# Linear attention: both norms from one set of statistics, and an own order of work for its first step

## What was changed

`both_norms_dve` and `both_rstd_act` take the place of the LayerNorm at the end of the experts and of the attention's first RMSNorm: the RMS factor comes from the LayerNorm's variance, `1 / sqrt(var + RMS_EPS * (var + LN_EPS))`, and is applied to `res` minus its mean; `h_tok` is written before `x_tok`. The RMSNorm before the feed-forward part stays as it was. The first step (`s == 0`) has an order of its own on all four engines, with its own bank order and its own event numbers (`FIRST`, `FIRST_SLOTS`), and the work on the gate tables moves from ahead of the loop into it. On GpSimd the copy of `res` into `x_tok` comes after the clearing of the pads. The lines that are taken out ahead of the loop (the same operations as those put into `s == 0`) are left out of the diff here.

```diff
                 "cv20 PT1 A1 cv21 A0 PT0 cv22 cv02 V eq"}
+        FIRST = {
+            "pe_front": "pk0 pk1 pq0 pq1 tkk0 tkk1 pv0 pv1 L1 L0 kk1 kk0 tkq0 tkq1 pv2",
+            "act_front": "xk0 xk1 xq0 xq1 siluk kd0 kd1 xv0 xv1 D1 D0 siluq sqq0 sqq1 xv2 siluv",
+            "pool_front": "pad Dm DX kdc T1",
+            "dve_front": "ck00 ck01 ck02 ck10 ck11 ck12 cq00 cq01 cq02 cq10 cq11 cq12 cc cv00 cv01 cv02 cv10 cv11 cv12 "
+                "PT1 A1 A0 PT0 cv20 cv21 cv22 V eq"}
+        nth_first = {name: n + 1 for members in FIRST.values() for n, name in enumerate(members.split())}
...
             n, per = nth[name]
-            return i * per + n
+            return nth_first[name] if i == 0 and name in nth_first else i * per + n
 
         def after(eng, name, i):
...
+        FIRST_SLOTS = ("pk0 0 xk0, pk1 0 xk1, pq0 0 xq0, pq1 0 xq1, tkk0 0 kd0, tkk1 0 kd1, pv0 0 xv0, pv1 0 xv1, L1 0 D1, "
+                       "L0 0 D0, kk1 0 A1, kk1 0 A1, kk0 0 PT0, kk0 0 PT0, tkq0 0 sqq0, tkq1 0 sqq1, pv2 0 xv2")
         slot, held = {}, []
         for s_ in range(NI + 2):
-            for entry in SLOTS.split(", "):
+            for entry in (SLOTS if s_ else FIRST_SLOTS).split(", "):
                 name, lag, freed = entry.split()
...
-        def rms_act(act, time, src):
+        def rms_act(act, time):
             if time:
                 after(act, "res0", NI - 1)
                 after(act, "res0", NI - 2)
-            for t in range(NT):
-                if time == 0:
-                    act.wait_ge(ln_done, NT * GDN_AT + t + 1)
-                ins = act.activation(g3_sqx[:, :], src[:, t, :], ACT.Square, accum_out=g3_ms[:, t:t + 1])
-                ins.then_inc(rms_sum, 1)
-                act.wait_ge(rms_sum, NT * time + t + 1)
-            act.wait_ge(rms_ms, time + 1)
-            act.activation(g3_ms[:, :], g3_ms[:, :], ACT.Sqrt).then_inc(rms_root, 1)
...
+        def both_norms_dve(dve, layer):
+
+            st = chains["dve"]
+            for t in range(NT):
+                ins = dve.bn_stats(stats[:, t, :], res[:, t, :])
+            st.done(ins)
+            st.wait()
+            for t in range(NT):
+                ins = dve.bn_aggr(mv[:, t, :], stats[:, t, :])
+            st.done(ins)
+            st.wait()
+            st.done(dve.tensor_scalar(rstd[:, :], mv[:, :, 1], LN_EPS, None, ALU.add))
+            st.wait()
+            dve.scalar_tensor_tensor(rms_rstd[:, :], rstd[:, :], RMS_EPS, mv[:, :, 1], ALU.mult, ALU.add)\
+                .then_inc(var_ready, 1)
+            dve.wait_ge(rstd_ready, layer)
+            st.done(dve.reciprocal(rms_rstd[:, :], rms_rstd[:, :]))
+            st.done(dve.reciprocal(rstd[:, :], rstd[:, :]))
+            st.wait()
+            for t in range(NT):
+                dve.tensor_scalar(h_tok[:, t, :], res[:, t, :], mv[:, t, 0:1], rms_rstd[:, t:t + 1],
+                                  ALU.subtract, ALU.mult).then_inc(rms_tok, 1)
+            for t in range(NT):
+                dve.tensor_scalar(x_tok[:, t, :], res[:, t, :], mv[:, t, 0:1], rstd[:, t:t + 1],
+                                  ALU.subtract, ALU.mult).then_inc(ln_done, 1)
+
+        def both_rstd_act(act, layer):
+            act.wait_ge(var_ready, layer)
+            act.activation(rms_rstd[:, :], rms_rstd[:, :], ACT.Sqrt)
+            act.activation(rstd[:, :], rstd[:, :], ACT.Sqrt).then_inc(rstd_ready, 1)
...
+                if s == 0:
+                    for m in range(2):
+                        for c in range(DC):
+                            project(f"pk{m}", m, c)
+                    for t in range(NT):
+                        for c in range(DC):
+                            ins = pe.matmul(bank[0][:, t * 2 * H:(t + 1) * 2 * H], h_T[:, c, t * P:(t + 1) * P],
+                                            g3_ab[:, c, :], start=(c == 0), stop=(c == DC - 1))
+                    ins.then_inc(t3_ab, 1)
+                    for m in range(2):
+                        for c in range(DC):
+                            project(f"pq{m}", 2 + m, c)
+                    pe.wait_ge(t3_g, 1)
+                    g = tabs[:, 0, :, :].rearrange("p t h -> p (t h)")
+                    pe.matmul(bank[1][:, 0:NT * H], upto[:, :], g, start=True, stop=True)
+                    pe.matmul(bank[1][:, NT * H:], below[:, :], g, start=True, stop=True)
+                    for b in range(NB):
+                        r = slice(CK * b, CK * b + CK)
+                        for hh in range(2):
+                            ins = pe.matmul(bank[2 + b][KP * hh:KP * hh + KP, 0:NT * H // 2], ones64[r, :],
+                                            tabs[r, 0, :, hh::2], start=True, stop=True)
+                    ins.then_inc(t3_G, 1)
+                    tok_kq("tkk0", 0, 0)
+                    tok_kq("tkk1", 1, 0)
+                    for m in range(2):
+                        for c in range(DC):
+                            project(f"pv{m}", 4 + m, c)
+                    exponents(1)
+                    exponents(0)
+                    products(1)
+                    products(0)
+                    tok_kq("tkq0", 0, 1)
+                    tok_kq("tkq1", 1, 1)
+                    for c in range(DC):
+                        project("pv2", 6, c)
+                    continue
...
+                if s == 0:
+                    load_exp_ln(act)
+                    act.activation(g3_bias[:, 1, :], g3_bias[:, 1, :], ACT.Exp).then_inc(t3_exp, 1)
+                    spread("xk0", xk, yk, 0, 0)
+                    spread("xk1", xk, yk, 1, 0)
+                    act.wait_ge(t3_ab, 1)
+                    ab = bank[0][:, :].rearrange("p (t n) -> p t n", t=NT)
+                    act.activation(tabs[:, 1, :, :], ab[:, :, H:], ACT.Exp, scale=-1.0).then_inc(t3_exp, 1)
+                    spread("xq0", xq, yq, 0, 2)
+                    spread("xq1", xq, yq, 1, 2)
+                    act.wait_ge(t3_neg, 1)
+                    act.activation(g3_t2[:, :, :], g3_t2[:, :, :], ACT.Exp).then_inc(t3_exp, 1)
+                    act.wait_ge(t3_one, 1)
+                    act.activation(g3_t2[:, :, :], g3_t2[:, :, :], ACT.Ln).then_inc(t3_ln, 1)
+                    after(act, "ck12", i)
+                    silu("siluk", lambda m: kq[i % 2][:, m, :, 0, :, :], yk, 2)
+                    keys(0)
+                    keys(1)
+                    load_exp_ln(act)
+                    act.wait_ge(t3_G, 1)
+                    act.activation(tabs[:, 2:4, :, :].rearrange("p i t h -> p (i t h)"), bank[1][:, :], ACT.Exp)
+                    for b in range(NB):
+                        ins = act.activation(egB[:, b, :, :].rearrange("p t h -> p (t h)"), bank[2 + b][:, 0:NT * H // 2], ACT.Exp)
+                    ins.then_inc(t3_done, 1)
+                    after(act, "pad", i)
+                    spread("xv0", xv, yv, 0, 4)
+                    spread("xv1", xv, yv, 1, 4)
+                    decays(1)
+                    decays(0)
+                    after(act, "cq12", i)
+                    silu("siluq", lambda m: kq[i % 2][:, m, :, 1, :, :], yq, 2)
+                    queries(0)
+                    queries(1)
+                    spread("xv2", xv, yv, 2, 4)
+                    after(act, "cv22", i)
+                    silu("siluv", lambda m: sv[:, m, :, :].rearrange("p c (b t) -> p c b t", b=NB), yv, VC)
+                    continue
...
         def gdn_pool(pool):
             st_ = chains["pool"]
-            pool.wait_ge(rms_tok, NT)
-            pool.wait_ge(res_moved, 16 * 8)
-            pool.tensor_copy(x_tok[:, :, :], res[:, :, :]).then_inc(x_moved, 1)
             pool.wait_ge(rms_blocks, 4)
             for t in (xk, xq):
                 st_.done(pool.memset(t[:, :, :, 0:PAD], 0.0))
             st_.wait()
             pool.sem_inc(g3_cleared, 1)
+            pool.wait_ge(rms_tok, NT)
+            pool.wait_ge(res_moved, 16 * 8)
+            pool.tensor_copy(x_tok[:, :, :], res[:, :, :]).then_inc(x_moved, 1)
...
+                if s == 0:
+                    clear_pad()
+                    mask_decays()
+                    scale_decays()
+                    decays(1)
+                    scale_keys()
+                    after(pool, "gM", 1)
+                    after(pool, "kdc", i)
+                    pairs()
+                    continue
...
+                if s == 0:
+                    dve.wait_ge(g3_cleared, 1)
+                    conv_k(0, 0)
+                    conv_k(0, 1)
+                    conv_k(0, 2)
+                    dve.wait_ge(t3_ab, 1)
+                    ab = bank[0][:, :].rearrange("p (t n) -> p t n", t=NT)
+                    dve.wait_ge(t3_exp, 2)
+                    st_.done(dve.tensor_tensor(g3_t1[:, :, :], ab[:, :, 0:H],
+                                               g3_bias[:, 0, :].unsqueeze(1).to_broadcast([P, NT, H]), ALU.add))
+                    st_.wait()
```

(87 more changed lines are left out.)

## What the kernel has to compute

```python
def _layernorm(x, axis=-1, eps=1e-05):
    m = jnp.mean(x, axis=axis, keepdims=True)
    v = jnp.var(x, axis=axis, keepdims=True)
    return (x - m) / jnp.sqrt(v + eps)
...
def rmsnorm(x, w, eps=EPS):
    return x * jax.lax.rsqrt(jnp.mean(x * x, axis=-1, keepdims=True) + eps) * w
def short_conv(x, w):
    K = w.shape[1]
    xp = jnp.pad(x, ((0, 0), (K - 1, 0), (0, 0)))
    out = sum((xp[:, k:k + x.shape[1], :] * w[:, k] for k in range(K)))
    return jax.nn.silu(out)
...
h = rmsnorm(x, rms1_w)
q = short_conv(h @ Wq, conv_q_w).reshape(b, t, H, DK)
k = short_conv(h @ Wk, conv_k_w).reshape(b, t, H, DK)
v = short_conv(h @ Wv, conv_v_w).reshape(b, t, H, DV)
q, k = (l2norm(q), l2norm(k))
g = -jnp.exp(A_log) * jax.nn.softplus(h @ Wa + dt_bias)
beta = jax.nn.sigmoid(h @ Wb)
o = gated_delta_rule(q, k, v, g, beta)
gate = (h @ Wg).reshape(b, t, H, DV)
o = rmsnorm(o, gnorm_w) * jax.nn.silu(gate)
...
x = _layernorm(x + _L0_ffn_ref(...), axis=-1)
x = _layernorm(x + _L1_attn_ref(...), axis=-1)
```

## Baseline

| What | Value |
|---|---|
| median of 3 runs | 1782.16 us (1778.64 to 1790.74) |
| profiled execution, its own time | 1786.85 us |
| its span in the trace | 1785.1 us |
| mean granted TensorE clock | 0.933 |
| busy: TensorE / weight load / VectorE / ScalarE / GpSimd | 88% / 58% / 66% / 42% / 25% |
| last `res` write of the experts ends, LayerNorm statistics begin | 352.91 us |
| first `level_y` of the second step begins | 421.45 us |
| TensorE busy, 350 to 360 us / 370 to 380 us / 410 to 420 us | 1.85 / 5.12 / 3.99 us of 10 |

### One profiled run, no edit

One profiled execution on the slowest core, in us unless ns is written; L12 is line 12 of the kernel. 1 busy time (PEld: TensorE's weight loads), 2 busy tenths in 40 slices (PEclk: granted clock), 3 DMA queues, 4 the chain that ended last, 5 costly groups with the idle time before them and its releaser, 6 DMA issues.

```text
span 1785.1 us, 65487 instructions
## 1 busy us (share of the span) xinstructions
PE 1571.5 (88%) x29500; PEld 1034.5 (58%) x29500; DVE 1172.0 (66%) x2212; ACT 748.2 (42%) x1390; POOL 445.1 (25%) x404
## 2 busy tenths in 40 slices
PE   7999959867899999899999999999998869988796
PEld 5666635534556665666666666566656644655553
DVE  5888744445877887786787788678768231444268
ACT  3344522253444445354444444434443131333357
POOL 4101000012522532451352344235234020100000
PEclk9899959967999999998999999899998679999899
DMA  3000001110000100000000000001000030000000
GB/s 93 1 2 1 1 18 31 60 56 3 24 12 4 32 12 24 12 12 24 13 12 24 13 12 32 4 12 33 12 4 12 3 90 24 1 1 1 1 1 25
DMA packets 24435, 33.62 MB, mean 19 GB/s; under 512 B 3955, under 2 KB 20323, under 8 KB 24163
## 3 DMA queue, kind: packets, MB, share of 16 engines
q1 hardware_dynamic: 24163, 29.49, 5.5%
HBM read 27.39 MB, written 1.05 MB: 16 GB/s over the span
## 4 chain that ended last, share of the span: by engine, by line
PE 66%; DVE 15%; POOL 8%; issue 7%; ACT 4%; DMA 0%; POOLq 0%; DVEq 0%; ACTq 0%; SPq 0%
PE ps L1205 10%; PE ps L1242 5%; POOL arena L1791 4%; PE ps L1229 4%; PE ps L1354 4%; PE ps L871 3%; PE ps L423 3%; PE ps L1374 3%; DVE arena L1858 3%; PE ps L435 2%; PE ps L1498 2%; DVE arena L1908 2%; PE ps L1283 2%; PE ps L1251 2%; PE ps L388 2%
## 5 line engine op out<-in xcount | busy, mean ns | idle before, releaser
L1858 DVE SCALAR_TENSOR_TENSOR arena<-arena,g_cw 128x512 f32<-128x512 f32 x336 | 328.7, 1017 | 15.5 <-ACT arena L1542 15.5
L1205 PE MATMUL ps<-x_T,g_kqv 128*128 128x512 f32 x448 | 244.6, 650 | 1.9 <-issue 1.3
L1541 ACT ACTIVATE arena<-ps 128x512 f32<-128x512 f32 x112 | 67.0, 598 | 242.6 <-PE ps L1205 239.4
L1242 PEld LDWEIGHTS ps<-arena 32*32 32x32 f32 x8192 | 83.9, 107 | 96.4 <-DVE arena L1918 52.5
L1229 PEld LDWEIGHTS ps<-arena 32*32 32x32 f32 x8192 | 82.3, 108 | 85.6 <-issue 40.7
L1242 PE MATMUL ps<-arena 32*32 32x16 f32 x8192 | 97.1, 182 | 39.1 <-issue 19.7
L1599 ACT ACTIVATE arena<-ps 128x384 f32<-128x384 f32 x80 | 37.6, 491 | 187.4 <-PE ps L1283 187.4
L1229 PE MATMUL ps<-arena 32*32 32x16 f32 x8192 | 93.4, 182 | 16.3 <-DVE arena L1913 7.3
L1354 PE MATMUL ps<-g_wg,x_T 128*128 128x384 f32 x256 | 102.3, 525 | 0.0
L681 DVE TENSOR_REDUCE arena<-ps 128x2 f32<-128x512 f32 x128 | 83.5, 682 | 25.2 <-PE ps L388 25.1
L1205 PEld LDWEIGHTS ps<-x_T,g_kqv 128*128 128x128 f32 x448 | 76.4, 197 | 40.2 <-issue 33.7
(11 more groups left out here) (342 smaller groups left out, 3310.8 us busy)
## 6 DMA issues: line engine op xcount, KB each, us to landing
g_kqv<-in_g_kqv SPq DMA_DIRECT2D x8, 896.0 KB, 4.6
g_wg<-in_g_wg SPq DMA_DIRECT2D x8, 384.0 KB, 3.0
g_wo<-in_g_wo SPq DMA_DIRECT2D x8, 384.0 KB, 3.0
m_wi<-in_m_wi SPq DMA_DIRECT2D x16, 128.0 KB, 2.2
arena<-in_f_w SPq DMA_DIRECT2D x2, 704.0 KB, 5.1
arena<-in_m_wgT SPq DMA_DIRECT2D x8, 176.0 KB
arena<-in_m_wuT SPq DMA_DIRECT2D x8, 176.0 KB
arena<-in_m_wdT SPq DMA_DIRECT2D x8, 176.0 KB
```

The lines of the kernel that those rows point to most:

```text
L1205: ins = pe.matmul(p[:, :], g3_kqv[:, c, blk * P:(blk + 1) * P], h_T[:, c, i % 2 * 512:(i % 2 + 1) * 512] .rearrange("p (c b t) -> p b c t" ...
L1242: ins = pe.matmul(bank[1][r, u * 16:(u + 1) * 16], W_c[r, u, :], Yc[r, u, :], start=True, stop=True)
L1858: dve.scalar_tensor_tensor(y[:, m, :, :], x[:, m, :, tap:tap + S], g3_cw[:, i // 2, w + m, tap:tap + 1], y[:, m, :, :], ALU.mult, ALU.add) ...
```

## A guess before measuring

A chain of short steps over all engines, none full, bounds the 68.5 us stretch; norms 4.4 us less, tables 6 us more, shorter work behind them: second step at 410.5 instead of 421.45, 11 us less, 1771 us, range 1764 to 1779.

## Measured

Run time went down by 0.67%.

The kernel after the change took 1772.68 us in the median of 20 runs (1765.17 to 1787.09). The kernel before, run beside it 20 times, took 1789.49 us (1773.25 to 1803.22). The ratio is 0.9933, with a 95% interval of 0.9907 to 0.9959: 12.0 us less (7.3 to 16.6).

What follows compares the result with a forecast made beforehand.

Steps and rivals of the forecast that it cites:

- The trade: First attention step: gate tables done near 387 instead of 381.1 us, 6 us more, then about 23.5 us to the second step.
- The main cause: GpSimd between mask and key scaling: key factors ready with the tables, so its 16.6 us idle wait goes.
- The norms: Between experts and attention: first scaled tile at about 358.2 instead of 362.58 us, 4.4 us less.
- The way to the other side: First step: ScalarE's evictions and table loads delay the tables to near 402 us; second step at 425.5, kernel 1786 us.

## Afterwards

### Why the prediction was right

**The size.** I forecast 11 us less, 0.6%, and measured was 0.67% (0.41 to 0.93), 12.0 us. The traces have 12.5 us of it in one stretch, from the LayerNorm statistics to the second step's first matmul: 68.5 us before, 56.1 after, 56.0 in a second trace. The gain reached the end nearly whole, as forecast, as far as the interval tells. That the absolute 1771 us lies so near 1772.68 is partly luck: the kernel before took 1782.16 us in the runs I started from and 1789.49 in those beside the change. Two misses cancel besides, told under "The trade".

**The main cause.** It is the order of the first step. With the new order alone and the old norms the stretch took 58.8 us, 9.8 of the 12.5 us, and the kernel 0.9963 of before. The forecast named the cause: before, GpSimd stood idle for 16.6 us until the key factors came, since the keys were convolved, transposed and normed among query and value work; now its scaling of the decays by them follows the mask at once. What it did not separate is that this has two parts. With both norms and the new order, but the tables of gates still in front of it, the stretch was 62.1 us; putting the tables between the projections brought it to 56.1. That 6.1 us comes from time in which the chain of the tables, some 16 us of small operations from the gate projection on, runs beside the key projections and convolutions; a part of it is clock, since with the tables in front the gate projection took 7.1 us at 0.50 instead of 3.5 us at 1.00, while the key projections no longer paid 2.2 us. Moving the decays forward, with the tables still in front, took away most of the 17.6 us that GpSimd's mask of the decays had waited there, and gained nothing (63.1 us), since VectorE's value convolutions, begun late, then ended last.

**The trade.** I forecast that the tables of gates would be done about 6 us later, and that 23.5 us would lie from there to the second step's first matmul instead of 40.4. Measured behind the statistics' start, the tables came at 32.8 instead of 28.2 us, 4.6 later, and 405.25 - 381.96 = 23.3 us lie from there to the first level. Inside the 23.3 us two errors cancel, and that is luck. From the tables to GpSimd's mask of the decays I had put 7.5 us, as before, and it took 5.3 us, with the decay products of TensorE at full clock and one behind the other (2.0 us for all of them, where before the first half alone took 2.0 and two projections of 1.7 us stood between the halves). Against it, I had VectorE's value convolutions fit beside it, at 0.68 us each, and they did not: six took 9.35 us, so that GpSimd waited 0.4 us for the matrices of the pairs behind them, and three more held the final transpose, which began at 404.5 us though the last pair operation had ended at 402.4.

**The norms.** The step that was mis-sized is the earlier norm and what it is worth. I had the first scaled tile 4.4 us earlier and 28.8 us from it to the tables; the tile came 5.2 us earlier, and the tables 28.3 us behind it, which makes the 4.6 us above. What the forecast did not see is that the earlier start lengthens the work behind it: with the new order and the old norms the tables came 25.8 us behind the tile. Of the 5.2 us only 2.7 came through there, and with the norms alone only 2.2. The gate projection took 7.1 us at a granted clock of 0.50 (1.2 GHz) where it had taken 4.9 us at 0.76, and in the whole change the key projections took 5.7 us at 0.64 where behind the old norms they took 3.5 at 1.00 (2.4 GHz). TensorE had been idle before them, and the earlier start falls into its low clock. Not the idle time alone does that: behind the old norms TensorE had been idle for longer (11.1 us against 6.0) and also began at 0.50, but there the clock was 1.00 some 4 us after the first transpose, behind the earlier norm only after 9 us, and with the norms alone it was still 0.50 when the gate projection ended, 12 us on. Why it rose later is not shown by any run. With 16 matmuls that nobody reads in that gap, the clock was 1.00 to the end of the gate projection, the key projections took 3.7 us and the stretch 53.3 us, 2.8 less. With the norms alone another 0.8 us went to a VectorE operation that ran beside GpSimd's copy of the tokens (1.23 us, and 0.42 before). The Trainium skill, "TensorE: Matmul & The Clock Gate", section "What's actually happening", calls the throttled clock the default state, which activity releases; the rows agree, 0.50 behind the idle gap and 1.00 where it was filled.

**The way to the other side** was a chain of tables held up by ScalarE's evictions and table loads until 49 us behind the statistics. They came at 32.8 us, so it did not come about.

### What to carry to other kernels

At the entry of this software pipeline no engine was full. In such a place, look for the operation on each engine that the next stage waits for last, and order all queues for the first pass by that, apart from the steady order. When one wait goes, ask at once which ends next: with the chain of small table operations in front, taking 10 us out of the mask's wait gained nothing, since the value convolutions behind it ended as late; running the chain beside the projections gained 6 us. A stage that starts earlier behind an idle TensorE may start at half its clock, so a gain on a front edge has to be read off at the back edge of the stretch. And where whole runs scatter by 1%, one stretch between two named instructions repeated to 0.1 us in two traces of one kernel, and told kernels apart that medians did not.

### What the hardware showed that I had not expected

The convolution, a VectorE operation with two 128 x 512 f32 inputs in SBUF, took 0.75 us each in a row of six while GpSimd stood idle. Of the next six, three began before GpSimd's mask at 387.24 us and took 0.75 us each; the last three, beside GpSimd's operations on 128 x 1024, took 2.49, 2.27 and 2.27 us, three times as long. The two rows from the timeline of the kernel after:

```profile
375.04 4.56 DVE L1928 SCALAR_TENSOR_TENSOR arena<-arena,g_cw 128x512 f32<-128x512 f32 x6
...
385.16 9.35 DVE L1928 SCALAR_TENSOR_TENSOR arena<-arena,g_cw 128x512 f32<-128x512 f32 x6 [0.50 <-ACT arena L1588]
```

GpSimd's own decay operation (same shape and operands' sizes) took 2.34 us beside the convolutions at 391.61, and 1.90 us at 381.96, beside a reduction and a small operation of VectorE with one tensor input each. The Trainium skill, "GPSIMD Engine Reference", section "Specifications", says that GpSimd shares its SBUF interfaces with VectorE and contends with its instructions that have two SBUF inputs; these rows agree, and show the price on both sides. The small operation (128 x 16, one tensor input) paid too: 0.99 us there, and 0.17 us with the tables in front, where GpSimd stood idle. No run isolated any of it.

The other surprise is the clock of a short stage: the same small matmuls of the gate projection, 32 in the trace, took 7.1 us at a granted clock of 0.50 with the norms alone, 4.9 us at 0.76 before, and 3.5 us at 1.00 in the whole change, where the key projections ran right ahead of them.
